# Places permuted within each 128 entries of a class list, and the four list writes of a group issued one a step

## The chip, the cores and the metric

One core of one Trainium2 chip runs the whole program. The metric is the device time of one execution in microseconds (us); less is better.

## The reference, cut to what matters

A graph layer and a mixture-of-experts layer over N = 10,000 rows of D = 1,024 numbers, with 10,000 edges:

```
x = x + gnn(layernorm(x), W, a, src, dst)
scores  = softmax(layernorm(x) @ gate_w + gate_b)          # 8 experts
weights, indices = top_k(scores, 2)
routed  = sum over the two chosen experts of weight * swiglu(layernorm(x), expert)
x = x + mean of two shared experts' swiglu(layernorm(x)) + routed
```

Each row (token) is sent to two of eight experts. The hidden width of an expert is 64.

## The kernel before, in words

The program has three stages. The **edge stage** (0 to about 1,080 us) takes the edges in 79 chunks of 128, gathers their rows, multiplies by W and adds the sums into the DRAM tensor `acc`. The **route stage** (about 1,080 to 1,965 us) takes the tokens in TL = 79 tiles of 128. For each tile it gathers the tile's rows of `acc` (`gather_acc`, L596, an indirect DMA issued by GpSimd), adds them to x, normalizes, transposes, computes the shared experts, stores the output row (`z_t`) and the normalized row (`xn` to `normed`), and finds the two best experts. The **expert stage** (to the end) takes BT = 105 tiles of 128 tokens which all have the same pair of experts, gathers their rows of `normed`, and adds the results to the output.

Between the last two stages stand the class lists. A pair of experts is a class (64 numbers, 28 real pairs). The DRAM tensor `listed` holds for each class CAP = 80 blocks of 128 int32 entries; a token's number is written at the place "class start + how many tokens of the class came before". The place is worked out by `place_rows` on TensorE (L1506) and `put_in_list` on VectorE (L1258), for a group of GROUP = 4 tiles at a time, and `write_list` on GpSimd (L633) writes the numbers with one indirect DMA of 128 four-byte elements for each tile. After the last write, one indirect DMA (L707) reads the rows of `listed` that hold the expert tiles.

The route stage is a software pipeline written out by hand: every engine has a function `route_step(j, c)` that lists what it does at step c for tiles c-1 to c+5. GpSimd at step c gathers `acc` for tile c+5, once x1 of tile c+3 is ready (`gather_acc`); computes the power for tile c+3 (`power_of`); at step 4g+4 counts group g (`count`); and at step 4g+5 issues all four writes of group g (`write_list`, L655). VectorE at step c does, in this order, the output of tile c-1, the gate product of tile c, x1 of tile c+3 (`residual`, L1148, which ends with L1163 and so releases the next gather), two subtractions, the weight of tile c+4 (`weight`, L1134, which waits for the gathered rows), one part of a group's routing (pick, classify, weigh, put_in_list, one of them at each step) and the shift of tile c+3. `put_in_list` waits at L1268 until the writes of the group before have landed, since `place_idx` has one buffer; `write_list` waits for the same at L635, since `tok` has one buffer. SyncE issues the store of the output, the load of `where`, the load of x and the store of `xn`.

Steps -4 to 2 and the last ones are written out; the loop in between has four steps a turn and runs ROUTE_LOOP = 17 times from step ROUTE_FROM = 3. All DMAs, those of GpSimd and those of SyncE, run on the same 16 DMA engines.

Of the kernel before, what the change touches and what calls it, by code (L numbers as in the profile page):

```python
# [43 lines left out]
KB = 64  # L44
HALF = D // 2
EDGE_STEPS = 10
ROUTE_STEPS = 28
GROUP = 4
UP_FIRST = 5
GROUPS = -(-TL // GROUP)  # L50
EXPERT_STEPS = 4
CAP = 80
# [1 line left out]
BT = (N + NE * (NE - 1) // 2 * (P - 1)) // P  # L54
XR = D + 4
BEYOND = 1.0e6
ROUTE_LOOP = (TL - 11) // 4
ROUTE_FROM = 3
EXPERT_LOOP = (BT - 9) // 4
POOL_K = (0, 2, 4, 6)  # L60

# [28 lines left out]
def build(nc, x, idx, keys, where0, w, a, up, gate_b, b1, b2, dn, ob, out):  # L90
# [15 lines left out]
    with whole:  # L106
# [62 lines left out]
        with tables:  # L169

            first = tile(tables, "first", [P, NE, D], f32r)
            with route:

                acc_t = tile(route, "acc_t", [P, 2, ROW])
                x_in = tile(route, "x_in", [P, 2, D])
                exp_y = tile(route, "exp_y", [P, D])
                shared_hi = tile(route, "shared_hi", [P, D], f32r)
                shared_lo = tile(route, "shared_lo", [P, D], f32r)
                down_b = tile(route, "down_b", [P, D], f32r)
                z_t = tile(route, "z_t", [P, 2, D])  # L180
                x1 = tile(route, "x1", [P, 4, D])
                xn = tile(route, "xn", [P, 2, D])
                down_b_raw = xn[0:KB, 1, :]
                xnT_hi = tile(route, "xnT_hi", [P, 2, KD, P], f32r)
                xnT_lo = tile(route, "xnT_lo", [P, 2, KD, P], f32r)
                up_b = tile(route, "up_b", [P, 2, P + NE], f32r)
                up_b_raw = x1[0:KB, 0, 0:2 * (P + NE)].rearrange("p (w n) -> p w n", w=2)
                two_ones = tile(route, "two_ones", [P, P], f32r)
                routed_b_raw = x1[:, 0, 2 * (P + NE):2 * (P + NE) + H]
                routed_b_hi = tile(route, "routed_b_hi", [P, H], f32r)  # L190
                routed_b_lo = tile(route, "routed_b_lo", [P, H], f32r)
                th = tile(route, "th", [P, P])
                glu_t = tile(route, "glu_t", [P, P])
                gT_hi = tile(route, "gT_hi", [P, P], f32r)
                gT_lo = tile(route, "gT_lo", [P, P], f32r)
                den = tile(route, "den", [P, 3])
                x_sum = tile(route, "x_sum", [P, 1])
                minus_mean = tile(route, "minus_mean", [P, 2])
                var = tile(route, "var", [P, 2])
                r_std = tile(route, "r_std", [P, 2])  # L200
                shift = tile(route, "shift", [P, 2])
                gates = tile(route, "gates", [P, GROUP, NE])
                top = tile(route, "top", [P, GROUP, NE])
                top_at = tile(route, "top_at", [P, GROUP, NE], mybir.dt.uint32)
                below_top = tile(route, "below_top", [P, GROUP, NE])
                exp_top = tile(route, "exp_top", [P, GROUP, NE])
                exp_sum = tile(route, "exp_sum", [P, 2, GROUP])
                chosen = tile(route, "chosen", [P, GROUP, 4])
                pair = tile(route, "pair", [P, 3, GROUP])
                in_class = tile(route, "in_class", [P, GROUP, NC])  # L210
                placed = tile(route, "placed", [P, GROUP, NC])
                place_f = tile(route, "place_f", [P, GROUP])
                place_idx = tile(route, "place_idx", [P, GROUP], i32)
                tok = tile(route, "tok", [P, GROUP], i32)
                two_classes = tile(route, "two_classes", [P, 2, NC])
                over = tile(route, "over", [P, CAP])
                tiles_of = tile(route, "tiles_of", [P, 1])
                begun = tile(route, "begun", [P, 2, NC])
                is_in = tile(route, "is_in", [P, NC])
                list_row = tile(route, "list_row", [P, NC])  # L220
                tile_f = tile(route, "tile_f", [P, 4])
                tile_i = tile(route, "tile_i", [P, 4], i32)
                ids = tile(route, "ids", [P, P], i32)
                ids_f = placed[:, 0:2, :].rearrange("p i c -> p (i c)")
                tok_ids = tile(route, "tok_ids", [P, TL], i32)
                class_no = tile(route, "class_no", [P, NC])
                class_row = tile(route, "class_row", [P, NC])
                first_of = tile(route, "first_of", [P, NC])
                second_of = tile(route, "second_of", [P, NC])
                full_rows = tile(route, "full_rows", [P, CAP])  # L230
                row_no = tile(route, "row_no", [P, 1])
                new_row = tile(route, "new_row", [P, 1])
                beyond = tile(route, "beyond", [P, 1])
                earlier_rows = tile(route, "earlier_rows", [P, P])
                earlier_classes = tile(route, "earlier_classes", [P, 2, NC])
                all_ones = tile(route, "all_ones", [P, P])
                counted = tile(route, "counted", [P, P])
# [87 lines left out]
        def _(sp):  # L325
# [146 lines left out]
            for u in range(2):  # L472
# [2 lines left out]
            sp.wait_ge(S["square_ready"], TL)  # L475
            sp.dma_start(second[:, :, :].rearrange("p e n -> p (e n)").bitcast(f32), second_d
                         ).then_inc(S["second_loaded"], 16)
            for c in range(TL, TL + 4):
                route_step(0, c)
            sp.wait_ge(S["table_known"], 1)  # L480
            for rows, cols, of in ((slice(0, P), slice(0, 2), slice(0, P)), (slice(2, P + 2), slice(2, 4), slice(0, P)),
# [10 lines left out]
        def _(pool):  # L492
# [137 lines left out]
                pool.tensor_tensor(out=r_std[:, c % 2:c % 2 + 1], in0=var[:, c % 2:c % 2 + 1],  # L630
                                   in1=minus_half[:, 0:1], op=ALU.pow).then_inc(S["power_ready"], 1)

            def write_list(g):  # L633

                wait(pool, S["list_written"], g * (16 * GROUP))  # L635
                pool.sem_inc(S["copies_begun"], 1)
                order.done(pool.tensor_copy(tok[:, 0:in_group(g)], tok_ids[:, bass.ds(g * GROUP, in_group(g))]))
                order.wait()
                pool.wait_ge(S["place_ready"], g + 1)
                pool.sem_inc(S["gathers_begun"], 1)  # L640
                for i in range(in_group(g)):
                    pool.indirect_dma_start(  # L642
                        out=listed, out_offset=bass.IndirectOffsetOnAxis(ap=place_idx[:, i:i + 1], axis=0),
                        in_=tok[:, i:i + 1], in_offset=None, bounds_check=NC * CAP * P - 1, oob_is_err=False
                        ).then_inc(S["list_written"], 16)

            def route_step(j, c):
                if is_tile(j, c + 5, TL) and (not isinstance(j, int) or c >= -3):
                    gather_acc(j, c + 5)
                if is_tile(j, c + 3, TL):  # L650
                    power_of(j, c + 3)
                if is_group(j, c, 4):
                    count(j + (c - 4) // GROUP)
                if is_group(j, c, 5):
                    write_list(j + (c - 5) // GROUP)  # L655

            def constants():

# [40 lines left out]
                for v in range(4):  # L699
                    route_step(j, v + ROUTE_FROM)  # L700
            order.leave(ROUTE_LOOP)
            for c in range(4 * ROUTE_LOOP + ROUTE_FROM, TL + 4):
                route_step(0, c)

            pool.wait_ge(S["table_known"], 1)
# [62 lines left out]
        def _(act):  # L768
# [172 lines left out]
            with act.Fori(0, ROUTE_LOOP) as j:  # L941
                for v in range(4):
                    route_step(j, v + ROUTE_FROM)
            for c in range(4 * ROUTE_LOOP + ROUTE_FROM, TL + 4):
                route_step(0, c)

            for u in range(2):
# [49 lines left out]
        def _(dve):  # L997
# [260 lines left out]
            def put_in_list(g):  # L1258

                n = in_group(g)  # L1260
                dve.wait_ge(S["placed_done"], g + 1)
                order.done(dve.tensor_tensor(out=placed[:, 0:n, :], in0=in_class[:, 0:n, :],
                                             in1=tg[:, 0:n * NC].rearrange("p (i c) -> p i c", i=n), op=ALU.mult))
                order.wait()
                dve.sem_inc(S["placed_seen"], 1)
                order.done(dve.tensor_reduce(out=place_f[:, 0:n], in_=placed[:, 0:n, :], axis=AX, op=ALU.add))
                order.wait()
                wait(dve, S["list_written"], g * (16 * GROUP))  # L1268
                if n < GROUP:
                    dve.tensor_copy(place_idx[:, 0:n - 1], place_f[:, 0:n - 1])  # L1270
                    dve.tensor_tensor(out=place_idx[:, n - 1:n], in0=place_f[:, n - 1:n], in1=beyond[:, :], op=ALU.add
                                      ).then_inc(S["place_ready"], 1)
                else:
                    dve.tensor_copy(place_idx[:, :], place_f[:, :]).then_inc(S["place_ready"], 1)

            def route_step(j, c):
                if is_tile(j, c - 1, TL) and not (isinstance(j, int) and c == TL):
# [48 lines left out]
                for v in range(4):  # L1326
                    route_step(j, v + ROUTE_FROM)
            order.leave(ROUTE_LOOP)
            for c in range(4 * ROUTE_LOOP + ROUTE_FROM, TL + 4):
                route_step(0, c)  # L1330

            dve.wait_ge(S["counts_done"], 1)
# [126 lines left out]
        def _(pe):  # L1459
# [126 lines left out]
            with pe.Fori(0, ROUTE_LOOP) as j:  # L1586
                for v in range(4):
                    route_step(j, v + ROUTE_FROM)
            for c in range(4 * ROUTE_LOOP + ROUTE_FROM, TL + 4):
                route_step(0, c)  # L1590

            pe.wait_ge(S["counted_ready"], GROUPS)
# [128 lines left out]
```

## Time and profile before

| what | value |
|---|---|
| median of 3 runs | 2714.71 us (2711.35 to 2717.97) |
| the profiled execution, its own time | 2691.64 us |
| its span in the trace | 2689.9 us |
| TensorE busy | 2354.8 us, 88% of the span |
| VectorE busy | 1801.3 us, 67% |
| GpSimd busy | 1161.3 us, 43% |
| ScalarE busy | 1101.6 us, 41% |
| DMA | 405.19 MB, mean 151 GB/s |

A busy share is an average over three stages with different limits. "The chain that ended last" is followed back from the last instruction, at each step to what released it. In the windows view the columns are the busy time of each engine in a stretch with its number of instructions, the granted TensorE clock (1.00 is 2.4 GHz), the mean busy share of the 16 DMA engines and the GB/s they moved; the share is put down to the moment at which a packet begins, so that a stretch can show more than 1.

### The profile page before, as it was taken

What the parts mean: (1) busy time and instruction counts of PE and PEld (TensorE: products, weight loads), DVE (VectorE), ACT (ScalarE), POOL (GpSimd) and SP (SyncE); (2) the same over time, 40 slices, a digit from 0 to 9 for tenths busy, and PEclk for the clock granted to TensorE, in tenths of its full rate; (3) what the DMA queues carried; (4) which work ended last, traced back from release to release, by engine and by line L of the source; (5) the groups of instructions that cost most, each with busy time, mean ns of one, the idle gap of its engine ahead of it and who ended that gap; (6) DMA issues with size and microseconds to landing.
All of it is one profiled execution on the core that took longest, in us unless ns stands there. A gap on an engine that the chain in (4) does not pass through costs nothing.

```text
span 2689.9 us, 51044 instructions
## 1 busy us (share of the span) xinstructions
PE 2354.8 (88%) x14017; PEld 2071.3 (77%) x14018; DVE 1801.3 (67%) x5348; ACT 1101.6 (41%) x1696; POOL 1161.3 (43%) x1329
## 2 busy tenths in 40 slices
PE   3999999999999999367777777867669999999997
PEld 3888888888888888366666666766569999999996
DVE  8666666666666665266767776767647777777775
ACT  3222223222223222265656665656324444444443
POOL 5555555545555554223333323323324444444443
PEclk9999999999999999678889898889879999999998
DMA  5444445555555555578888888878644577677540
GB/s 186 128 133 133 137 136 143 149 144 151 152 150 149 150 149 134 138 246 180 207 180 185 206 197 180 196 183 192 167 77 82 122 158 161 145 163 149 106 76 5
DMA packets 182985, 405.19 MB, mean 151 GB/s; under 512 B 74410, under 2 KB 89454, under 8 KB 182634
## 3 DMA queue, kind: packets, MB, share of 16 engines
q0 software_dynamic: 83248, 206.89, 33.3%
q1 hardware_dynamic: 99706, 197.94, 28.3%
q8 instruction: 14, 0.23, 0.0%
q14 instruction: 17, 0.14, 0.0%
HBM read 249.76 MB, written 227.80 MB: 178 GB/s over the span
## 4 chain that ended last, share of the span: by engine, by line
PE 69%; DMA 12%; issue 9%; DVE 5%; POOL 3%; ACT 1%; POOLq 0%; SPq 0%; DVEq 0%; ACTq 0%
PE hp L1466 32%; PE pu L1624 10%; DMA acc_t<-acc,where_t 9%; PE agg L1484 5%; PE pu L1626 4%; PE tp L1612 3%; PE dp L1650 2%; PE tg L1651 2%; PE tg L1650 2%; PE dp L1651 2%; POOL listed L642 2%; PE dp L1566 1%; DVE x L1154 1%; PE tp L1530 1%; DMA listed<-tok,place_idx 1%
## 5 line engine op out<-in xcount | busy, mean ns | idle before, releaser
L1466 PE MATMUL hp<-w_hi,aggT_hi 128*128 128x512 f32 x1264 | 404.6, 401 | 0.0
L1624 PE MATMUL pu<-up_hl,x_hi 128*128 x1680 | 401.5, 336 | 0.6 <-DVE h_t L1412 0.6
L1466 PE MATMUL hp<-w_hi,aggT_lo 128*128 128x512 f32 x1264 | 397.4, 396 | 0.0
L1466 PE MATMUL hp<-w_lo,aggT_hi 128*128 128x512 f32 x1264 | 397.3, 396 | 0.0
L1626 PE MATMUL pu<-up_hl,x_lo 128*128 x1680 | 374.1, 223 | 0.0
L1626 PEld LDWEIGHTS pu<-up_hl,x_lo 128*128 128x128 f32 x1680 | 322.8, 192 | 0.0
L1624 PEld LDWEIGHTS pu<-up_hl,x_hi 128*128 128x128 f32 x1680 | 317.2, 189 | 1.1 <-issue 1.1
L602 POOL DMA_INDIRECT acc_t<-acc,where_t x79 | 88.7, 1123 | 476.1 <-DVE minus_mean L1163 378.2
L741 POOL DMA_INDIRECT out<-sum_t,put x105 | 168.1, 1601 | 281.7 <-DVE w_two L1389 198.8
L1466 PEld LDWEIGHTS hp<-w_lo,aggT_hi 128*128 128x128 f32 x1264 | 237.8, 188 | 57.7
L1466 PEld LDWEIGHTS hp<-w_hi,aggT_lo 128*128 128x128 f32 x1264 | 237.6, 188 | 57.3
L1466 PEld LDWEIGHTS hp<-w_hi,aggT_hi 128*128 128x128 f32 x1264 | 232.1, 189 | 50.1
L1373 DVE SCALAR_TENSOR_TENSOR sum_t<-tg,w_two,left 128x1024 f32<-128x1024 f32 x105 | 134.8, 1283 | 124.6 <-ACT left L955 124.6
L1546 PE MATMUL pu<-up_hl,xnT_hi 128*128 128x272 f32 x632 | 202.1, 320 | 10.1 <-DVE xnT_lo L1185 10.1
L797 ACT ACTIVATE x_e<-dst_rows,affine 128x1024 f32<-128x1024 f32 x79 | 98.4, 1245 | 263.5 <-DVE affine L1079 263.5
L1548 PE MATMUL pu<-up_hl,xnT_lo 128*128 128x272 f32 x632 | 194.4, 308 | 0.0
L1547 PE MATMUL pu<-up_hl,xnT_hi 128*128 128x272 f32 x632 | 193.8, 307 | 0.0
L508 POOL DMA_INDIRECT src_rows<-in_x,edge_idx x79 | 98.9, 1251 | 195.9 <-DMA src_keys<-in_keys 183.7
L535 POOL DMA_INDIRECT where<-edge_no,first_idx x79 | 81.8, 1035 | 232.9 <-DVE first_idx L1073 224.4
L809 ACT ACTIVATE result<-hp 128x1024 f32<-128x1024 f32 x79 | 80.9, 1024 | 235.8 <-PE hp L1466 225.6
L1484 PEld LDWEIGHTS agg<-same,x_e 128*128 128x128 f32 x1264 | 156.4, 195 | 26.2 <-ACT x_e L797 10.9
L1484 PE MATMUL agg<-same,x_e 128*128 128x128 f32 x1264 | 157.4, 279 | 18.7 <-ACT x_e L797 18.7
(225 smaller groups left out, 5566.9 us busy)
## 6 DMA issues: line engine op xcount, KB each, us to landing
acc<-result SPq DMA_DIRECT2D x79, 520.0 KB, 5.1
x_in<-in_x SPq DMA_DIRECT2D x79, 512.0 KB, 3.5
normed<-xn SPq DMA_DIRECT2D x78, 512.0 KB, 3.2
out<-z_t SPq DMA_DIRECT2D x78, 512.0 KB, 6.0
up_raw<-in_up SPq DMA_DIRECT2D x38, 136.0 KB, 4.8
src_keys<-in_keys SPq DMA_DIRECT2D x79, 64.0 KB, 2.9
w_raw<-in_w SPq DMA_DIRECT2D x8, 512.0 KB, 9.8
second_d<-first SPq DMA_DIRECT2D x1, 4096.0 KB, 13.1
```

Source lines behind the costliest of these rows:

```text
L508: pool.indirect_dma_start(out=rows[:, s, :], out_offset=None, in_=x, in_offset=bass.IndirectOffsetOnAxis(ap=edge_idx[s][:, col:col + 1], a ...
L741: pool.indirect_dma_start(out=out, out_offset=bass.IndirectOffsetOnAxis(ap=put[u][:, :], axis=0), in_=sum_t[:, u, :], in_offset=None, boun ...
L1373: dve.scalar_tensor_tensor(out=sum_t[:, u, :], in0=tg[:, :], scalar=w_two[:, c % 4, 1:2], in1=left[:, :], op0=ALU.mult, op1=ALU.add).then_ ...
L1466: mm = pe.matmul(out_ap[:, c0:c1], left, right[:, c0:c1], start=s, stop=e)
L1484: pe.matmul(agg[:, d * P:(d + 1) * P], x_e[:, s, d * P:(d + 1) * P], same[:, s, :], start=True, stop=True)
L1546: pe.matmul(to, xnT_hi[:, u, d, :], columns(d, 0), start=d == 0, stop=False)
L1547: pe.matmul(to, xnT_hi[:, u, d, :], columns(d, 1), start=False, stop=False)
L1548: pe.matmul(to, xnT_lo[:, u, d, :], columns(d, 0), start=False, stop=False)
L1624: pe.matmul(to, x_hi[:, u, d, :], own, start=d == 0 and i == 0, stop=False, skip_group_check=True)
L1626: mm = pe.matmul(to[:, 0:P], x_lo[:, u, d, :], own[:, 0, :, :], start=False, stop=d == KD - 1, skip_group_check=True)
L1650: pe.matmul(to[:, h:h + HALF], g_hi[:, u, i, :], flat[0][:, at], start=True, stop=False)
L1651: mm = pe.matmul(to[:, h:h + HALF], g_lo[:, u, i, :], flat[1][:, at], start=False, stop=True)
```

## The change

Two edits. First, the place within a block of 128 entries is permuted: with p = 0 to 127 the place in the block, the new one is (p mod 8) * 16 + (p div 8). Neighbours p and p+1 then lie 16 entries (64 bytes) apart, and the block, 512 bytes, stays the same block. The last block of a class is then filled with gaps between the tokens. VectorE does it in int32 with five more instructions a group (six where the group is not full). Second, GpSimd issues the four writes of group g at steps 4g+5, 4g+6, 4g+7 and 4g+8, one at each, behind that step's `gather_acc` and `power_of`, instead of all at step 4g+5. The copy of the token numbers, and the waits at L635 and L639, stay at step 4g+5. The loop begins at step 5 and has 16 turns, and two more steps are written out at the end.

```diff
-ROUTE_STEPS = 28
+ROUTE_STEPS = 31
+LINES = 8
+LINES_BITS = 3
+LINE_BITS = 4
-ROUTE_LOOP = (TL - 11) // 4
-ROUTE_FROM = 3
+ROUTE_LOOP = (TL - 13) // 4
+ROUTE_FROM = 5
...
-            def write_list(g):
+            def copy_tokens(g):
 
                 wait(pool, S["list_written"], g * (16 * GROUP))
                 pool.sem_inc(S["copies_begun"], 1)
                 order.done(pool.tensor_copy(tok[:, 0:in_group(g)], tok_ids[:, bass.ds(g * GROUP, in_group(g))]))
                 order.wait()
-                pool.wait_ge(S["place_ready"], g + 1)
+
+            def write_list(g, i):
+
+                if i >= in_group(g):
+                    return
+                if i == 0:
+                    copy_tokens(g)
+                    pool.wait_ge(S["place_ready"], g + 1)
                 pool.sem_inc(S["gathers_begun"], 1)
-                for i in range(in_group(g)):
-                    pool.indirect_dma_start(
-                        out=listed, out_offset=bass.IndirectOffsetOnAxis(ap=place_idx[:, i:i + 1], axis=0),
...
+                pool.indirect_dma_start(
+                    out=listed, out_offset=bass.IndirectOffsetOnAxis(ap=place_idx[:, i:i + 1], axis=0),
...
-                if is_group(j, c, 5):
-                    write_list(j + (c - 5) // GROUP)
+                for i in range(GROUP):
+                    if is_group(j, c, 5 + i):
+                        write_list(j + (c - 5 - i) // GROUP, i)
...
-            for c in range(4 * ROUTE_LOOP + ROUTE_FROM, TL + 4):
+            for c in range(4 * ROUTE_LOOP + ROUTE_FROM, TL + 6):
...
                 order.done(dve.tensor_reduce(out=place_f[:, 0:n], in_=placed[:, 0:n, :], axis=AX, op=ALU.add))
                 order.wait()
+                order.done(dve.tensor_copy(place_i[:, 0, 0:n], place_f[:, 0:n]))
+                order.wait()
+                dve.tensor_scalar(out=place_i[:, 1, 0:n], in0=place_i[:, 0, 0:n], scalar1=LINES - 1,
+                                  scalar2=LINE_BITS, op0=ALU.bitwise_and, op1=ALU.logical_shift_left)
+                dve.tensor_scalar(out=place_i[:, 2, 0:n], in0=place_i[:, 0, 0:n], scalar1=LINES_BITS,
+                                  scalar2=P // LINES - 1, op0=ALU.logical_shift_right, op1=ALU.bitwise_and)
+                order.done(dve.tensor_scalar(out=place_i[:, 0, 0:n], in0=place_i[:, 0, 0:n], scalar1=-P,
+                                             scalar2=None, op0=ALU.bitwise_and))
+                order.wait()
+                order.done(dve.tensor_tensor(out=place_i[:, 1, 0:n], in0=place_i[:, 1, 0:n],
+                                             in1=place_i[:, 2, 0:n], op=ALU.bitwise_or))
+                order.wait()
                 wait(dve, S["list_written"], g * (16 * GROUP))
+                placing = dve.tensor_tensor(out=place_idx[:, 0:n], in0=place_i[:, 0, 0:n], in1=place_i[:, 1, 0:n],
+                                            op=ALU.bitwise_or)
                 if n < GROUP:
-                    dve.tensor_copy(place_idx[:, 0:n - 1], place_f[:, 0:n - 1])
-                    dve.tensor_tensor(out=place_idx[:, n - 1:n], in0=place_f[:, n - 1:n], in1=beyond[:, :], op=ALU.add
-                                      ).then_inc(S["place_ready"], 1)
-                else:
-                    dve.tensor_copy(place_idx[:, :], place_f[:, :]).then_inc(S["place_ready"], 1)
+                    order.done(placing)
+                    order.wait()
+                    placing = dve.tensor_tensor(out=place_idx[:, n - 1:n], in0=place_idx[:, n - 1:n],
+                                                in1=beyond[:, :], op=ALU.add)
+                placing.then_inc(S["place_ready"], 1)
```

## Rows read from the trace of the kernel before

**Rows 1.** The page: the span.
```profile
span 2689.9 us, 51044 instructions
```

**Rows 2.** Waits, 1220 to 1900 us: who waited for whom, total us, times, longest.
```profile
DVE den L1138 <- DMA acc_t<-acc,where_t: 94.8, 17, 8.9
DVE z_t L1198 <- PE dp L1566: 32.5, 16, 3.0
DVE shift L1169 <- POOL r_std L630: 30.2, 34, 2.9
```

**Rows 3.** Windows: the loop's stretch, and two parts of one group.
```profile
1220.00:1900.00 680.00, 511.14 (x3016) 457.77 (x3014) 475.17 (x1292) 417.44 (x628) 229.50 (x340) 0.89 0.85 191
1386.50:1402.00 15.50, 9.82 (x58) 8.80 (x56) 6.70 (x21) 5.73 (x9) 3.78 (x6) 0.89 0.94 110
1402.00:1419.00 17.00, 13.27 (x76) 12.15 (x77) 13.46 (x34) 12.09 (x19) 3.45 (x7) 0.80 0.68 238
```

**Rows 4.** Timeline of GpSimd, one group: start, us, instruction.
```profile
1377.51 1.13 POOL L602 DMA_INDIRECT acc_t<-acc,where_t  x1 [6.08 <-DVE minus_mean L1163]
1380.65 1.13 POOL L642 DMA_INDIRECT listed<-tok,place_idx  x1 [0.93 <-POOL tok L637]
...
1385.16 0.97 POOL L642 DMA_INDIRECT listed<-tok,place_idx  x1 [0.31 <-issue]
1386.43 1.06 POOL L602 DMA_INDIRECT acc_t<-acc,where_t  x1 [0.30 <-issue]
```

**Rows 5.** Timeline of VectorE: the end of x1 at each step, and one wait.
```profile
1376.44 0.15 DVE L1163 TENSOR_SCALAR minus_mean<-x_sum 128x1 f32<-128x1 f32 x1
1384.05 0.15 DVE L1163 TENSOR_SCALAR minus_mean<-x_sum 128x1 f32<-128x1 f32 x1
1393.52 0.15 DVE L1163 TENSOR_SCALAR minus_mean<-x_sum 128x1 f32<-128x1 f32 x1
1401.76 0.15 DVE L1138 TENSOR_SCALAR den<-acc_t 128x1 f32<-128x1 f32 x1 [6.76 <-DMA acc_t<-acc,where_t]
1407.78 0.15 DVE L1163 TENSOR_SCALAR minus_mean<-x_sum 128x1 f32<-128x1 f32 x1
1417.55 0.15 DVE L1163 TENSOR_SCALAR minus_mean<-x_sum 128x1 f32<-128x1 f32 x1
```

**Rows 6.** Chain that ended last: start, us; four of 17 gathers behind list writes.
```profile
1223.48 17.29 DMA acc_t<-acc,where_t
...
1427.55 11.12 DMA acc_t<-acc,where_t
...
1784.97 17.45 DMA acc_t<-acc,where_t
1827.64 11.15 DMA acc_t<-acc,where_t
```

**Rows 7.** Gathers of `acc_t`, 1210 to 1900 us: time from issue to landing.
```profile
DMA to landing us min/median/max: 4.2/4.8/13.2
```

**Rows 8.** DMA issues: the writes of `where` in the edge stage, median us to landing.
```profile
where<-edge_no,first_idx POOLq DMA_INDIRECT x79, 2.8
```

**Rows 9.** Groups of VectorE by line, 1220 to 1900 us: an instruction on 128x4.
```profile
L1228 DVE SCALAR_TENSOR_TENSOR pair<-pair 128x4 f32<-128x4 f32 x17 | 2.7, 162 | 0.6
```

**Rows 10.** Chain that ended last, behind the loop: start, us, what.
```profile
1925.56 0.31 POOL listed L642
...
1929.53 12.46 DMA listed<-tok,place_idx
...
1945.84 13.74 DMA listed<-tok,place_idx
1960.36 4.02 DMA ids<-listed,tile_i
```

**Rows 11.** Windows behind the loop: no engine works, the list writes are under way.
```profile
1936.00:1942.00 6.00, 0.00 (x0) 0.00 (x0) 0.00 (x0) 0.00 (x0) 0.00 (x0) 0.70 0.20 16
1942.00:1954.00 12.00, 0.80 (x2) 0.50 (x2) 3.52 (x16) 0.00 (x0) 3.18 (x4) 0.50 1.19 306
```

More of the change, by code:

```diff
@@ L213, in build @@
                 place_idx = tile(route, "place_idx", [P, GROUP], i32)
+                place_i = tile(route, "place_i", [P, 3, GROUP], i32)
                 tok = tile(route, "tok", [P, GROUP], i32)
@@ L477, in _ @@
                          ).then_inc(S["second_loaded"], 16)
-            for c in range(TL, TL + 4):
+            for c in range(TL, TL + 6):
                 route_step(0, c)
@@ L638, in write_list @@
                 order.wait()
-                pool.wait_ge(S["place_ready"], g + 1)
-                pool.sem_inc(S["gathers_begun"], 1)
-                for i in range(in_group(g)):
-                    pool.indirect_dma_start(
-                        out=listed, out_offset=bass.IndirectOffsetOnAxis(ap=place_idx[:, i:i + 1], axis=0),
-                        in_=tok[:, i:i + 1], in_offset=None, bounds_check=NC * CAP * P - 1, oob_is_err=False
-                        ).then_inc(S["list_written"], 16)
+            def write_list(g, i):
[4 more added lines that the diff above has]
+                    pool.wait_ge(S["place_ready"], g + 1)
+                pool.sem_inc(S["gathers_begun"], 1)
+                pool.indirect_dma_start(
+                    out=listed, out_offset=bass.IndirectOffsetOnAxis(ap=place_idx[:, i:i + 1], axis=0),
+                    in_=tok[:, i:i + 1], in_offset=None, bounds_check=NC * CAP * P - 1, oob_is_err=False
+                    ).then_inc(S["list_written"], 16)
             def route_step(j, c):
@@ L943, in _ @@
                     route_step(j, v + ROUTE_FROM)
-            for c in range(4 * ROUTE_LOOP + ROUTE_FROM, TL + 4):
+            for c in range(4 * ROUTE_LOOP + ROUTE_FROM, TL + 6):
                 route_step(0, c)
@@ L1328, in _ @@
             order.leave(ROUTE_LOOP)
-            for c in range(4 * ROUTE_LOOP + ROUTE_FROM, TL + 4):
+            for c in range(4 * ROUTE_LOOP + ROUTE_FROM, TL + 6):
                 route_step(0, c)
@@ L1588, in _ @@
                     route_step(j, v + ROUTE_FROM)
-            for c in range(4 * ROUTE_LOOP + ROUTE_FROM, TL + 4):
+            for c in range(4 * ROUTE_LOOP + ROUTE_FROM, TL + 6):
                 route_step(0, c)
```

## The prediction

> **What bounds the kernel now.** The edge stage and the expert stage are not touched, so I read the route stage, first by its waits. In the 680 us of the loop VectorE works 475.2 us [rows 3] and so idles 205. The first row of its waits is the gather of `acc`: 94.8 us in 17 waits [rows 2], one for each turn of four steps. The timeline of GpSimd shows which gather that is: not the one ahead of the list writes, but the one behind them. The four writes are issued from 1380.65 to 1386.1, the next gather at 1386.43 [rows 4], and its rows are there at 1401.76, when VectorE has idled 6.76 us [rows 5]. The chain that ended last has 17 such pieces, from 11.12 to 17.45 us [rows 6], where a gather takes 4.8 in the median [rows 7].
>
> The steps, from one end of x1 to the next, are 7.61, 9.47, 14.26 and 9.77 us, together 41.1 [rows 5]; the mean turn is 680 / 17 = 40.0 [rows 3]. The first is the step without disturbance. The second is longer since the four issues hold GpSimd, so that the power comes late (part of the 30.2 us of shift behind r_std [rows 2]). The third waits for the gather. In the fourth VectorE waits for TensorE (32.5 us in 16 waits [rows 2]), whose granted clock fell: 0.80 in the mean of that stretch [rows 3], between the levels 2.4 and 1.2 GHz, after TensorE had idled for the gather.
>
> While the list writes are under way, the DMA engines are taken but move little: share 0.94 at 110 GB/s, against 0.68 at 238 GB/s just behind [rows 3]. Behind the loop it is plainer: four writes go out from 1925.56 and land 12.46 us behind the last issue, at 1942.0 [rows 10], and from 1936 to 1942 nothing works and 16 GB/s flow [rows 11]. So 512 writes of four bytes take 16.4 us, 4.1 for each DMA of 128. Yet 128 four-byte writes of `where`, at random places, land in 2.8 us with their issue [rows 8]. Small writes are not dear as such; these are dear by where they go. From the reference's inputs I counted the classes: two of them hold 3,603 and 3,586 of the 10,000 tokens, so that each write DMA puts some 46 tokens into neighbouring entries of each.
>
> **Part 1, the permutation.** What it removes, if entries in the same 64 bytes are what makes writes wait for each other: before, 16 successive tokens of a class share 64 bytes; after, 46 tokens spread over 8 or more lines, six or fewer in each, and neighbours in time are apart. The price of a write DMA is bounded by 4.1 us (as now) and by 2.8 (the scattered writes [rows 8], most of which is issue and round trip, not time in which others are blocked). I take the lower end, since a write with neighbours far apart is nearest to that row.
> What it adds: five VectorE instructions a turn, 0.16 us each [rows 9], each dependent one some 0.2 with its gap: 0.9 us in a full stage, so 17 x 0.9 = 15 us, in a step that is VectorE's own. Bounds: 0 (if they fall into a wait) and 5 x 0.25 = 1.25 a turn, 21 us. I take 15. What is queued behind them is the shift, then ScalarE's xn, and TensorE's transposes; all move with it.
>
> **Part 2, one write a step.** GpSimd issues the same number of DMAs. For i = 1 to 3 the issue, 1.1 us with 0.3 between, lies behind the power and ends some 3 us before the next x1, so it costs nothing; if the step shrank under about 5 us it would cost. The second step loses its excess: 9.47 - 7.61 = 1.9 us a turn. No gather has more than one write ahead of it. The gather is issued 1.07 us behind x1 and is due 7.9 us later (1377.51 [rows 4] to the weight, one step and 1.4 behind x1), so 4.8 us of landing leave 3.1 of slack.
> Two waits get tighter: `tok` (L635) and `place_idx` (L1268) want all writes of the group before. The last of them is now issued one step ahead instead of four: about 7.5 us of room, against a landing near 2.8 to 4.1 plus issue. No cost at either price.
> SyncE's queue is past nothing; its stores only find the rings freer.
>
> **The sum for the loop.** From the waits: 94.8 us go; of 32.5 behind TensorE I take 20 (in the step with the counting matmuls TensorE is the longer even at full clock, some 0.7 us); of 30.2 behind the power 25; less 15 added: 125. From the steps: four of 7.6 with 0.3 for that TensorE step and 0.9 added are 31.6, and as the DMAs have to move 2.05 MB a step (four transfers of 0.51 MB) I add 0.4 for gathers that come late: 32.0 a turn against 40.0, 17 x 8.0 = 136. DMA allows it: 238 GB/s at a share of 0.68 is 350 at 1, so 2.05 MB need 5.9 us of 8.0. I take 130. Bounds: 100 and 160.
>
> **Behind the loop.** The last two groups' writes stand in the chain one behind the other: 12.46 and 13.74 us behind their last issues [rows 10]. At about 3 to 5 us each (beside the load of the second table, 306 GB/s from 1942 to 1954 [rows 11]) some 9 and 9 go; but the last z_t store and the table load, 4 MB, end not before about 1945, so of 18 I take 15. Bounds 0 and 18.
>
> Sum: 130 + 15 = 145 us. The profiled execution took 2691.6 us, 1.7 more than its span [rows 1], and would take 2547. The median of the runs shown is 23.1 us above it; the difference carries over, so 2714.7 - 145 = **2570 us**.
>
> **Rival A: the permutation does nothing, the spreading does part.** The unit in which writes hinder each other may be larger than 64 bytes; the block of 512 keeps its entries. For it: I counted for each of the 17 groups how many of its 512 places fall in the same aligned 1,024 bytes. The gathers of 11.12, 11.15, 17.29 and 17.45 us [rows 6] belong to counts of 115, 152, 188 and 199; over all 17 the correlation is 0.75, with 512-byte units 0.16. The 64-byte count is 16 in each group and can explain no difference. Against: it tells of the spread, 6 us, not of the mean. Then each write still costs 4.1 us in which 110 GB/s flow, 0.45 MB; the other 1.6 MB take 4.6 at 350: 8.7 us a step, 35 to 36 a turn with the added instructions, 17 x 4.7 = 80 saved, nothing behind the loop: **2635 us**.
 The trace's counts at 512 bytes (0.16) do not bear that unit out, those at 1,024 leave the rule's sense standing.
>
> **Rival B: slower, by the wait for the group before.** The writes land late, so L635 holds GpSimd, with the power, the gather and so x1 behind it, and L1268 holds VectorE, with the shift and xn behind it. It costs from a landing of about 7.5 us on, and outweighs the 8.0 us of a turn from about 15.5 on. For it: four writes take 16.4 us [rows 10], and rings filled by 2.05 MB a step. Against: one write has a quarter of their entries. At a landing of 17 it gives 1.5 x 17 = 26 us more: **2740 us**.
>
> **Rival C: nothing to measure.** The DMA share is 0.85 over the loop [rows 3]; if that is work and not stalls, 34 of 40 us stay, and with 0.9 added and queues in every step the turn stays near 40: **2712 us**. Against: a share of 0.94 moves 110 GB/s where 0.68 moves 238 [rows 3], so most of it is stall.
>
> **Chances.** Forecast 0.52, A (with all between it and the forecast) 0.36, B 0.07, C 0.05. The range leaves out B and C and a little on the fast side: 2545 (the loop at 160, the rest at 10) to 2675 (A with half its gain). The forecast's own range is 2545 to 2605. About 0.2% can be told from no change: faster 0.89, within 0.04, slower 0.07.
>
> **What would show it.** Right: the waits of den behind `acc_t` fall from 94.8 us to under 15; a turn of 31 to 33 us; windows of the loop above 235 GB/s; behind the loop landings under 6 us instead of 12.46 and 13.74. Part 1 wrong, part 2 right: turns of 35 to 36 and the two pieces behind the loop as long as before, since there the writes still go out one behind the other. Wrong altogether: `tok` L637 or `place_idx` at the head of the waits.

## The result, and the profile after

The change makes the kernel faster: 2537.85 us in the median of 4 runs (2536.82 to 2539.61), against 2713.03 for the kernel before in 4 runs (2710.29 to 2717.97). The ratio is 0.9353, with a 95% interval of 0.9337 to 0.9369: 175 us less. The forecast was 2570 us, with a range of 2545 to 2675, so the kernel is faster than the range allows. The profiled execution of after took 2539.6 us, 152.0 less than that of before (2691.6). These two differences, 175 and 152, are the first thing to explain.

The page of after has the span and, in its 40 slices, the GB/s of the DMA engines: 235 to 248 through most of the route stage, against a mean of 191 in the loop before [rows 3]:

```profile
span 2537.7 us, 51191 instructions
GB/s 192 119 135 141 142 131 139 144 150 151 143 141 154 158 153 147 133 138 243 243 248 242 242 242 244 235 244 206 127 77 95 154 157 153 156 156 144 106 62 3
```

The waits of the loop, 1220 to 1740 us (the loop is shorter now, so the window is), who waited for whom, total us, times, longest:

```profile
DVE shift L1180 <- POOL r_std L634: 9.2, 16, 0.8
...
DVE z_t L1209 <- PE dp L1591: 3.0, 15, 0.3
POOL tok L641 <- DMA listed<-tok,place_idx: 2.3, 2, 1.6
...
DVE place_idx L1292 <- DMA listed<-tok,place_idx: 1.0, 1, 1.0
```

The row of `den` behind `acc_t` [rows 2] is gone altogether, the wait for TensorE is a tenth of what it was, that for the power less than a third. The two waits of rival B are there, but with 3.3 us in all. The window of the loop, with the columns of [rows 3], shows the granted clock at 1.00 (2.4 GHz) instead of 0.89, and VectorE busy 471 of 520 us, 91% instead of 70%:

```profile
1220.00:1740.00 520.00, 453.89 (x2932) 401.36 (x2931) 471.32 (x1340) 405.86 (x611) 217.58 (x328) 1.00 0.80 243
```

GpSimd's timeline of one group (start, us, instruction) answers to [rows 4]. The gathers go out 7.60, 7.52, 8.18 and 8.20 us behind one another, each with one write about 2.2 us behind it, or 3.7 where the write waits for the places or stands behind the count:

```profile
1375.26 1.12 POOL L652 DMA_INDIRECT listed<-tok,place_idx  x1 [1.59 <-DVE place_idx L1292]
1379.78 1.04 POOL L606 DMA_INDIRECT acc_t<-acc,where_t  x1 [3.40 <-DVE minus_mean L1174]
...
1387.38 1.03 POOL L606 DMA_INDIRECT acc_t<-acc,where_t  x1 [4.24 <-DVE minus_mean L1174]
...
1394.90 1.03 POOL L606 DMA_INDIRECT acc_t<-acc,where_t  x1 [4.17 <-DVE minus_mean L1174]
...
1403.08 1.03 POOL L606 DMA_INDIRECT acc_t<-acc,where_t  x1 [3.34 <-DVE minus_mean L1174]
...
1411.28 1.05 POOL L606 DMA_INDIRECT acc_t<-acc,where_t  x1 [3.40 <-DVE minus_mean L1174]
```

For the length of a turn I take the first write of group 0 and that of group 17, over 17 turns. In after they are at 1217.69 and 1754.19:

```profile
1217.69 1.12 POOL L652 DMA_INDIRECT listed<-tok,place_idx  x1 [1.51 <-DVE place_idx L1292]
...
1754.19 1.12 POOL L652 DMA_INDIRECT listed<-tok,place_idx  x1 [0.93 <-POOL tok L641]
```

This gives 31.56 us a turn. The same two writes of before lie at 1217.71 and 1899.24: 40.09 us. Of the 152 us between the two profiles the loop gives 145.0 (17 x 8.53), the part from there to the gather of the lists 10.3, and the expert stage takes 3 back, no more than it scatters between executions (728 to 733 us over all the runs below that do it in full).

### The profile page after: what moved, and what is told of

Same layout as the page of the kernel before. It is cut to its first block, busy times and chain, and to the rows that moved or that the text cites. A ratio compares the mean times of both kernels' runs of the same rounds, so it can differ in the third digit from the quotient of the medians.

```text
span 2537.7 us, 51191 instructions
## 1 busy us (share of the span) xinstructions
PE 2311.3 (91%) x14017; PEld 2026.8 (80%) x14018; DVE 1813.5 (71%) x5448; ACT 1101.2 (43%) x1696; POOL 1152.9 (45%) x1329
## 4 chain that ended last, share of the span: by engine, by line
PE 69%; issue 12%; DVE 11%; DMA 3%; POOL 2%; ACT 1%; DVEq 1%; SPq 0%; POOLq 0%
PE hp L1491 34%; PE pu L1649 11%; PE agg L1509 5%; PE pu L1651 4%; PE tp L1637 4%; DVE x L1165 3%; PE dp L1675 2%; PE tg L1676 2%; PE dp L1676 2%; PE tg L1675 2%; DVE xnT_lo L1196 2%; PE pu L1660 1%; POOL r_std L634 1%; DVE x L1170 1%; DVE glu_t L1188 1%
## 5 line engine op out<-in xcount | busy, mean ns | idle before, releaser
L606 POOL DMA_INDIRECT acc_t<-acc,where_t x79 | 82.5, 1045 | 326.2 <-DVE minus_mean L1174 289.5
L1571 PE MATMUL pu<-up_hl,xnT_hi 128*128 128x272 f32 x632 | 190.8, 302 | 11.3 <-DVE xnT_lo L1196 11.3
L1573 PE MATMUL pu<-up_hl,xnT_lo 128*128 128x272 f32 x632 | 184.5, 292 | 0.0
L1572 PE MATMUL pu<-up_hl,xnT_hi 128*128 128x272 f32 x632 | 183.8, 291 | 0.0
L820 ACT ACTIVATE result<-hp 128x1024 f32<-128x1024 f32 x79 | 80.9, 1024 | 236.5 <-PE hp L1491 226.3
```

What stands on the lines that cost most here:

```text
L1571: pe.matmul(to, xnT_hi[:, u, d, :], columns(d, 0), start=d == 0, stop=False)
L1572: pe.matmul(to, xnT_hi[:, u, d, :], columns(d, 1), start=False, stop=False)
L1573: pe.matmul(to, xnT_lo[:, u, d, :], columns(d, 0), start=False, stop=False)
```

## The experiments

All turns below are measured in the same way. "Before" in a ratio is the kernel before, timed on the same chip.

**e1_before: the kernel before once more.** No edit.

> The kernel before, once more, with a profile and times on one chip. Open is why the profiled execution of before (2691.6 us) lay 23 us under its median while that of after did not. If the stalls behind the list writes vary from one execution or chip to the next (theory V), an execution near 2713 shows turns longer than 40.1 us in the loop by about 1.3 us, and the other stages as before. If the other stages vary (theory W), the turn is 40.1 us again and the edge or expert stage is longer by some 20 us.

2714.7 us, ratio 1.0 (0.9984 to 1.0016), and this time the profiled execution took as long. The timeline of GpSimd:

```profile
1218.81 1.13 POOL L642 DMA_INDIRECT listed<-tok,place_idx  x1 [0.95 <-POOL tok L637]
...
1922.00 1.13 POOL L642 DMA_INDIRECT listed<-tok,place_idx  x1 [0.94 <-POOL tok L637]
```

A turn is 41.36 us, and from 1220 to 1900 us VectorE waits longer for the gathers than in [rows 2], though one wait fewer falls into the window:

```profile
DVE den L1138 <- DMA acc_t<-acc,where_t: 107.2, 16, 10.0
```

17 x 1.27 = 21.7 us of the 25.4 between the two spans lie in the loop. Theory V holds: the execution profiled first was one with mild stalls.

**e12_before_again: a third time.**

> The kernel before a third time, for the size of its stalls: in two executions the turn was 40.09 us (2691.6 us in all) and 41.36 us (2717). If the stalls alone make the difference between executions, total minus 17 turns stays within 4 us of 2012.5, whatever the total.

2711.09 us, ratio 0.9991 (0.9977 to 1.0005); a span of 2714.0 with a turn of 41.47. Less 17 turns, the three spans are 2008.4, 2012.1 and 2009.1 us, all within the 4 us. What varies between executions of before is the stall. The first profile was an unusual one: none of the 70 other timed executions of before took less than 2703.65 us, against its 2691.64. Why its stalls were milder, by its chip or by chance, stays open.

**e2_perm_only and e3_spread_only: one half of the change each.** e2 puts the four writes back to one step:

```diff
-                for i in range(GROUP):
-                    if is_group(j, c, 5 + i):
-                        write_list(j + (c - 5 - i) // GROUP, i)
+                if is_group(j, c, 5):
+                    for i in range(GROUP):
+                        write_list(j + (c - 5) // GROUP, i)
```

> The permutation alone, all four writes at step 4g+5. Theory L (writes wait for each other when they share 64 bytes): the gather behind the writes lands in under 8 us instead of 11 to 17; the four issues still hold GpSimd for 1.9 us a turn, so a turn of 33 to 35 us, in all 2570 to 2600 us, and the landings behind the loop as short as in after (under 8 us). Theory C (the unit is 512 bytes or more, and the spreading did it all): a turn of 40 to 41 us and 2715 to 2735 us.

e3 keeps the spread writes and puts back the old end of `put_in_list`, without the permutation.

> One write a step, places not permuted. Theory L: each write still blocks the DMA engines for some 4 us, so a turn of 34 to 37 us and 2620 to 2660 us, and behind the loop 12 to 14 us of landing as in before. Theory C: as fast as after or faster by the five instructions left out, a turn of 30.5 to 31.6 us and 2520 to 2540 us.

e2: 2589.24 us, ratio 0.9546 (0.952 to 0.9571), a turn of 34.37: theory L, in its range for the turn and the total. e3: 2663.07 us, ratio 0.9824 (0.9801 to 0.9847), a turn of 38.70: slower than either theory had it. From e1's 41.36 us a turn, the permutation alone takes 7.0, the spreading alone 2.7, the two together 9.8: they add up.

One expectation for e2 missed. The gather behind the writes should have landed in under 8 us; of 16 such gathers between 1200 and 1760 us the median took 8.9 and the longest 11.0, and a small wait is left, here from 1220 to 1740 us:

```profile
DVE den L1149 <- DMA acc_t<-acc,where_t: 16.2, 13, 2.9
```

Counted from the reference's inputs, this is what the permutation does and what it leaves. The fullest line of 64 bytes gets 16 entries from one DMA before; after, it gets 6.2 in the mean and 7 at most. But the four DMAs of a group together still put 15.5 entries into the fullest line. The runs with fixed places below (e17 against e7) show that this second number counts too.

Why the spreading alone does so little stand in its waits, 1220 to 1740 us:

```profile
DVE den L1149 <- DMA acc_t<-acc,where_t: 86.8, 21, 7.9
POOL acc_t L606 <- ACT exp_y L869: 46.7, 9, 6.4
POOL acc_t L606 <- DMA where_t<-where: 30.5, 6, 6.0
POOL tok L641 <- DMA listed<-tok,place_idx: 17.6, 6, 7.2
DVE place_idx L1285 <- DMA listed<-tok,place_idx: 12.7, 5, 5.0
```

The gathers are still late, now more of them (21 waits in this stretch of 520 us, against 17 in 680 us [rows 2]), the loads of `where` are late too, and the last two rows are rival B's mechanism at work: the wait for the group before, with 30 us. Behind the loop of e3 the chain that ended last has landings of list writes of 12.59 and 6.86 us, where 12 to 14 were expected.

**e4_half_lines: neighbours 32 bytes apart.** As e2, with LINES = 16, LINES_BITS = 4, LINE_BITS = 3.

> As the permutation alone, but with neighbours 32 bytes apart (16 places of 8 entries) instead of 64, so that p and p+1 may share 64 bytes. If only the number of entries in the same 64 bytes counts (46 tokens over 8 lines either way), as fast as e2 within 5 us. If it is neighbours in time in the same 64 bytes, the stalls come back in part: 20 to 60 us over e2. Theory C: as e2, near 2725 us.

2594.96 us, ratio 0.958 (0.9555 to 0.9605): 5.7 us over e2, just past the 5 us expected, but with intervals that overlap and a turn of 34.40 against 34.37. That every second pair of neighbours shares 64 bytes does no harm that shows.

**e5 to e10, e14, e16, e17: where the writes go, by itself.** These leave the class lists empty: the writes go to a spare tensor, at places computed from the token number, so that the pattern is the same for every DMA; the expert stage gathers nothing, and only the turn is read. All four writes are at one step, as in e2. The edit, here that of e7 (p, 0 to 127, is the partition number, T the tile):

```diff
-                    out=listed, out_offset=bass.IndirectOffsetOnAxis(ap=place_idx[:, i:i + 1], axis=0),
+                    out=spare, out_offset=bass.IndirectOffsetOnAxis(ap=place_idx[:, i:i + 1], axis=0),
...
+                tk = tok_ids[:, bass.ds(g * GROUP, n)]
+                dve.tensor_scalar(out=place_i[:, 1, 0:n], in0=tk, scalar1=15,
+                                  scalar2=4, op0=ALU.bitwise_and, op1=ALU.logical_shift_left)
+                dve.tensor_scalar(out=place_i[:, 2, 0:n], in0=tk, scalar1=4,
+                                  scalar2=7, op0=ALU.logical_shift_right, op1=ALU.bitwise_and)
+                order.done(dve.tensor_scalar(out=place_i[:, 0, 0:n], in0=tk, scalar1=-128,
+                                             scalar2=1, op0=ALU.bitwise_and, op1=ALU.logical_shift_left))
```

The others change the masks and shifts: e5 place = 16 x token; e6 place = token; e8 (p & 15) * 256 + p // 16 + 4096 T; e9 256 T + 16 (p // 8) + (p & 7); e10 128 T + 16 (p & 7) + p // 8; e14 2048 T + 256 (p & 7) + p // 8; e16 as e10 with 256 T; e17 as e7, but tiles 2k and 2k+1 in the same 256 entries, 8 in each line.

> Leaves the class lists empty: the 79 write DMAs go to a spare tensor, at places worked out from the token number, here 16 entries (64 bytes) apart, so that no two writes share 64 bytes; the expert stage then gathers nothing, so only the route stage is read. All four writes at step 4g+5. Both theories (64 bytes, or 1,024 bytes, as the unit in which writes hinder each other): no stall, the gather behind the writes lands in 5 to 6 us, a turn of 33.3 to 34 us; that is the floor for four issues at one step.

> The same with the places one behind the other: the 128 writes of a DMA fill 8 lines of 64 bytes, 16 in each, in one block of 512 bytes. Both theories: a stall at least like that of before (11 to 17 us), a turn of 40 us or more.

> The same with 16 lines of 64 bytes and 8 entries in each, neighbours in different lines, all 128 writes of a DMA within one 1,024 bytes. Theory 64 bytes: about half the entries to a line and neighbours apart, so little stall, a turn under 36 us and equal to e8 within 1 us. Theory 1,024 bytes: as bad as e6, 40 us or more.

> As e7 (16 lines, 8 entries in each), but each line in 1,024 bytes of its own. Theory 64 bytes: as e7 within 1 us a turn. Theory 1,024 bytes: no stall, as e5, and 5 us a turn or more under e7.

> As e7 (writes to a spare tensor, class lists left empty; 16 lines of 64 bytes with 8 entries in each), but eight successive partitions write into the same line instead of every sixteenth. If only the number of entries to a line counts, as e7: a turn of 33.2 us. If it matters that neighbours, which are written at nearly the same time, share a line, the stall comes back in part: 34 to 40 us.

> As e6 (writes to a spare tensor, class lists left empty; 8 lines, 16 entries in each, 42.4 us a turn), but with the permutation of the change: the same 8 lines and 16 entries, neighbours 64 bytes apart. If the number of entries to a line counts, a stall as in e6, about 42 us a turn. If the order counts, no stall or little: 33.2 to 35 us.

> As e10 (writes to a spare tensor, class lists left empty; 8 lines with 16 entries in each, neighbours in different lines, 40.65 us a turn), but each of the 8 lines in 1,024 bytes of its own instead of all in one block of 512. If the unit is the line of 64 bytes, as e10: a turn of 40 to 42 us. If it is 512 or 1,024 bytes, here with 16 writes to each unit: no stall, 33.2 us, as in e8.

> As e10 (writes to a spare tensor, class lists left empty; a DMA fills 8 lines of 64 bytes, 16 entries in each, in one block of 512 bytes, 40.65 us a turn), but each DMA's block in 1,024 bytes of its own, so that 1,024 bytes take 128 writes of one DMA instead of 256 of two. If the stall goes by the full lines in one block, as e10: 40 to 41 us. If it goes by the writes to 1,024 bytes in flight, it falls by half of its 7.5 us or more: under 37 us.

> As e7 (writes to a spare tensor, class lists left empty; a DMA writes 8 entries into each of 16 lines in 1,024 bytes, 33.20 us a turn), but two successive DMAs share the same 1,024 bytes and fill its lines together, 8 entries each. If what counts is the entries that one DMA puts into a line (8), as e7: 33.2 us. If it is what is written to the same 64 or 1,024 bytes within the group's four DMAs, a stall near e10's: 37 to 41 us.

The last column but one is the time from issue to landing of the gather of `acc` right behind the four writes, the median of those between 1200 and 1760 us (13 to 17 a run; for e16 from the chain that ended last).

| run | lines of 64 B x entries by one DMA | where | turn, us | gather behind, us | all, us |
|---|---|---|---|---|---|
| e5 | 128 x 1 | 8 KB | 33.19 | 4.3 | 2560.7 |
| e7 | 16 x 8 | 1,024 B | 33.20 | 5.8 | 2563.84 |
| e8 | 16 x 8 | each line in its own 1,024 B | 33.29 | 6.2 | 2563.91 |
| e9 | 16 x 8, neighbours together | 1,024 B | 33.21 | 7.3 | 2566.0 |
| e17 | 16 x 8, two DMAs fill the same lines | 1,024 B for two | 35.26 | 9.5 | 2604.46 |
| e14 | 8 x 16 | each line in its own 1,024 B | 35.04 | 10.0 | 2598.07 |
| e10 | 8 x 16 | 512 B, two DMAs in 1,024 B | 40.65 | 13.9 | 2693.08 |
| e16 | 8 x 16 | 512 B, in 1,024 B of its own | 40.69 | 14.0 | 2699.88 |
| e6 | 8 x 16, neighbours together | 512 B, two DMAs in 1,024 B | 42.36 | 15.9 | 2731.2 |

These nine ran on three chips, on which before took 2708 us (e5 to e8), 2710 to 2713 (e9, e10, e16, e17) and 2722 (e14); for before that is up to 0.8 us a turn, so small differences between runs with stalls on different chips say nothing.

The wait that makes most of the difference is always the same. In e10, from 1220 to 1740 us:

```profile
DVE den L1150 <- DMA acc_t<-acc,where_t: 76.5, 13, 6.8
```

In e14 it is

```profile
DVE den L1150 <- DMA acc_t<-acc,where_t: 22.8, 11, 2.6
```

in e17

```profile
DVE den L1150 <- DMA acc_t<-acc,where_t: 23.6, 12, 4.1
```

and in e5, e7 and e8 there is no such row. The same 128 writes of four bytes cost nothing in the turn, or 9 us, by their places alone. In pairs: eight entries to a line cost the turn nothing wherever the lines lie (e7, e8), and in whatever order they come (e9). Filling a line with 16 costs 1.8 to 2.1 us a turn, by one DMA (e14) or by two (e17). With 128 writes, 16 entries to a line also means 8 lines instead of 16; e17, with 16 lines, is the run that parts the two. If these full lines are also packed into one block of 512 bytes it costs 5.6 more (e10 over e14), and a second DMA in the same 1,024 bytes adds nothing (e16 equals e10). The half of a line is not the unit: e7, e14 and e17 all put eight entries into each half that they write (e17 one half by each of its two DMAs), and e14 and e17 stall where e7 does not.

The landings show more than the turn does, as the turn sees a gather only when it is late. Over all gathers of `acc` from 1220 to 1740 us, e5 and e9 have:

```profile
DMA to landing us min/median/max: 3.9/4.5/5.4
DMA to landing us min/median/max: 4.2/4.9/8.5
```

The writes of e7 to e9 do hold up the gather behind them, by 1.5 to 3 us against e5, and by more, it seems, when neighbours share a line (7.3 in e9, 5.8 in e7; 15.9 in e6, 13.9 in e10). The schedule takes this up: VectorE needs the rows about 8 us after the issue. So what is harmless here could cost in a tighter schedule.

Neither the line nor a larger unit is the whole of it: e14 speaks for the line, since with 16 writes to each 1,024 bytes a larger unit alone should have shown nothing; e10 over e14 speaks for a larger unit as well. My expectation for e14 was one or the other, 40 to 42 or 33.2, and it came out between; so did e17, for which 33.2 or 37 to 41 stood. e2's gather, 8.9 us, lies near e17's 9.5: each DMA puts few entries into a line, and the group fills it. What in the memory does all this was not tried.

With e5 as the floor, the 2.8 us a turn between e2 (34.37) and after (31.56) can be split. e5 has one VectorE instruction fewer, 0.18 us by e13 below, so the floor is 33.4. About 1.0 us of e2 is then stall that was left, as its wait for the gathers says (16.2 us in some 15 turns). The other 1.8 us is the price of four issues at one step, for which the prediction had 1.9: VectorE waits 35.3 us for r_std in e5 from 1220 to 1740 us, and 9.2 in after.

**e11_on_gpsimd: the permutation computed by GpSimd.** VectorE stops at `place_f`; GpSimd rounds down p/8 and p/128 by a cast and adds up 16 p - 127 (p // 8) + 112 (p // 128), eight instructions:

```diff
-                order.done(dve.tensor_copy(place_i[:, 0, 0:n], place_f[:, 0:n]))
...
+                    pool.tensor_scalar(out=place_i[:, 0, 0:n], in0=place_f[:, 0:n], scalar1=1.0 / 8, scalar2=-7.0 / 16,
+                                       op0=ALU.mult, op1=ALU.add)
...
+                    order.done(pool.tensor_copy(place_idx[:, 0:n], place_m[:, 0, 0:n]))
```

> The change, with the permutation computed by GpSimd (eight instructions of its own, behind its copy of the token numbers, where it waits 1.6 us for the places anyway), so that VectorE has six fewer a group than in after. If VectorE's instructions lie on the path, as the forecast's sum has it (0.9 us a turn, here with the cast 1.1), the turn falls from 31.56 to 30.4 to 30.8 us, in all 13 to 20 us less than after: 2518 to 2525 us. If the later writes push the next gather or make the waits of the group before end last, no gain.

2556.63 us, ratio 0.9431 (0.9407 to 0.9455), a turn of 32.50: 0.94 longer instead of shorter. GpSimd's timeline shows why:

```profile
1379.32 0.22 POOL L664 TENSOR_SCALAR place_m<-place_i 128x4 f32<-128x4 int32 x1
1379.62 1.22 POOL L667 TENSOR_TENSOR place_m<-place_m 128x4 f32<-128x4 f32 x1
1380.92 0.20 POOL L670 TENSOR_TENSOR place_m<-place_m 128x4 f32<-128x4 f32 x1
1381.29 0.98 POOL L674 CAST place_idx<-place_m 128x4 int32<-128x4 f32 x1 [0.17 <-POOL place_m L670]
1383.26 1.10 POOL L678 DMA_INDIRECT listed<-tok,place_idx  x1 [0.98 <-DVE minus_mean L1200]
1384.67 1.05 POOL L607 DMA_INDIRECT acc_t<-acc,where_t  x1 [0.31 <-issue]
```

The write goes out at 1383.26, behind the x1 of the next step (1382.27), so that the gather and the power behind it are late, and VectorE waits 1.26 us for r_std at 1386.70. From 1220 to 1740 us its waits for r_std are 36.4 us, against 9.2 in after. The expectation named this as the way in which it could fail, but with no gain as the outcome, not a loss.

**e13_twice and e15_reduce_to_int: the price of VectorE's instructions.** e13 does the six permuting instructions a second time, into a spare tile. e15 leaves one out: the reduction writes int32 itself.

```diff
-                order.done(dve.tensor_reduce(out=place_f[:, 0:n], in_=placed[:, 0:n, :], axis=AX, op=ALU.add))
-                order.wait()
-                order.done(dve.tensor_copy(place_i[:, 0, 0:n], place_f[:, 0:n]))
+                    order.done(dve.tensor_reduce(out=place_i[:, 0, 0:n], in_=placed[:, 0:n, :], axis=AX, op=ALU.add))
```

> The change with VectorE's six permuting instructions done twice (the first time into a spare tile). If they lie on the path in full, as the forecast's sum has it, their six and the gaps, some 1.0 to 1.2 us, come on top of the turn of 31.56 us: 32.6 to 32.8 us, in all 17 to 20 us over after. If a wait behind them takes them up (the shift behind r_std, z_t behind TensorE), under 5 us.

> The change with the places reduced straight into int32, one VectorE instruction and one gap fewer, 0.2 us a turn. If VectorE bounds the turn in that step: 31.36 us a turn and 3 to 4 us less than after in all.

e13: 2560.0 us, ratio 0.9409 (0.9388 to 0.9431), a turn of 32.66, 1.10 more for six instructions: 0.18 each with its gap, all on the path. e15: 2534.65 us, ratio 0.931 (0.9293 to 0.9327), a turn of 31.40, 0.16 less. That is what was expected of it, and the fastest kernel here, but 3.2 us below after lie within what can be told from no change; the turn, not the total, shows it, and at 0.16 us not by much: the four runs e5, e7, e8 and e9 differ by 0.10.

## Why the prediction was right or wrong, point by point

**The step that failed is the one from the profiled execution to the median**: "the median of the runs shown is 23.1 us above it; the difference carries over". It did not. For the profiled execution the forecast was 2547 us, and 2539.6 were measured; with the 23.1 on top, even the fast end of the range (2545) lay over the measured 2537.85. The difference was itself made of what the change removes: e1 and e12 show it as 1.3 to 1.4 us of stall a turn, 17 times. Without the stalls little is left to vary: the four runs of after lie within 2.8 us. Had I set the sum against a turn of 41.4, 17 x (41.4 - 32.0) + 15 = 175 us would have stood there, the measured gain, but in part by luck: the turn of 32.0 is 0.44 too long, 7.5 us in all, and the 15 behind the loop 4.7 too many. Of the 30 us by which the gain was undersized, 23 are this step and 7 the sum. Nothing in the trace of before told how its execution stood to others, but the range could have had both readings in it.

**The loop**: 130 us forecast, 145 measured against the same profile. The instructions added were sized right: 0.9 us a turn forecast, five at 0.18 by e13. "Six or fewer" tokens in each line was near: 6.2 in the mean, 7 at most. Undersized were the gains: the 0.4 us that I kept for late gathers is zero, since no gather is waited for; of the 32.5 us behind TensorE nearly all went, not 20, as the clock stayed at 1.00; of the 30.2 behind the power 21 went, not 25; and the turn came out at 31.56, not 32.0. I also took 130 where the count by steps gave 136.

**Behind the loop**: 15 forecast, 10.3 measured, and one of the things to look for failed. The landings in the chain that ended last:

```profile
1790.12 7.16 DMA listed<-tok,place_idx
...
1801.14 3.06 DMA listed<-tok,place_idx
...
1804.99 4.60 DMA ids<-listed,tile_i
```

Both are shorter than 12.46 and 13.74 [rows 10], but the first is over the 6 us named. What I had missed stands in GpSimd's timeline:

```profile
1788.55 1.10 POOL L621 TENSOR_TENSOR counted<-counted,in_class 128x64 f32<-128x64 f32 x3 [4.02 <-PE tg L1546]
1790.12 0.99 POOL L652 DMA_INDIRECT listed<-tok,place_idx  x1 [0.47 <-issue]
```

The fourth write of group 18 now belongs to the step of the count of group 19, which waits 4 us for TensorE; it goes out 6.6 us behind the third (1783.56), and just behind the load of the second table (issued at 1787.12). The late issue is the cost of moving a write past a wait that does not matter in the loop. That the landing of 7.16 us is long because of the table's load is likely from these rows, but was not tried by itself.

**Rival A** said that the permutation does nothing. It is refuted by e2 (7.0 us a turn) and by e3, which is rival A as a kernel: 2663 us where it gave 2635. Its price was too low as it let every other transfer flow; e3 shows gathers, loads of `where` and the wait for the group before all late. Its evidence, the count of writes in the same 1,024 bytes, was a correlation over 17 groups; e16 against e10 halves that count and changes nothing. The 512-byte reading of it, for which I cited the Trainium skill (DMA: Bandwidth & Descriptors, Specifications: below 512 bytes the engine does a read-modify-write), is refuted as it stood: the permutation moves no entry out of its block and takes 7.0 us a turn away. It is not without sense: full lines in one 512-byte block are dearer by 5.6 us a turn than the same lines apart.

**Rival B**, the wait for the group before, is not what happened in after, but real: 30 us in e3. The prediction had "no cost at either price" for its two waits; they cost 3.3 us in the 520 us shown, so a few landings took longer than the 7.5 us of room.

**Rival C** took the DMA share of 0.85 for work. The share was 0.80 after the change, at 243 GB/s instead of 191: so most of it was stall.

## What to carry to other kernels

A scatter of four-byte elements can hold up all DMA traffic by where its elements fall: many into the same 64 bytes, and these lines close together. Spreading neighbours over more lines is one cheap permutation, and it took away 7.0 of 9.8 us a turn; issuing the scatters apart from each other is worth having on top, but without the permutation it moves the stall to more transfers. And where a profiled execution is faster than the median, ask first whether the difference is made of the very wait that the change removes.

## What the runs showed of the hardware that I had not expected

Scatters of 128 elements of four bytes cost between nothing and 9 us in a turn of four of them by their places alone (33.2 us a turn against 42.4 in the table above). The turn hides the first part of it, as the gather behind them has some 3 us of slack: its landing rises from 4.3 us (one entry to a line) over 5.8 to 7.3 (eight) and about 10 (16, lines apart or filled by two DMAs) to 13.9 to 15.9 (full lines in one block).

The three profiled executions of the kernel with stalls differ by up to 25.4 us, of which 22 to 23 lie in the stalls of the loop; what makes them longer or shorter stays open.

In e11 two GpSimd operations on 128x4 elements took 1.22 and 0.98 us, where others of that size beside them took 0.2. The first lies over VectorE's 1.22 us instruction of the same moment:

```profile
1379.56 1.22 DVE L1191 SCALAR_TENSOR_TENSOR x<-exp_y,x_in 128x1024 f32<-128x1024 f32 x1
1381.01 1.22 DVE L1196 CUSTOM_DVE_ANT_0 x<-x,acc_t 128x1024 f32<-128x1024 f32 x1 [0.22 <-DVE x L1191]
```

The second ends with that of 1381.01. That the one holds the other up is what the rows suggest; it was not tried by itself.
